# Holding back the last weight casts behind the shared weights, and one tile moved between cores

## What was changed

The casts that are left when the own tiles are through are issued only after the last stores of rows (`st_x`, `spill`) and the loads of two shared weights (`ld_s1`, `ld_s3`) have landed. Beside that, place 2 has 16 own tiles instead of 15, and place 3 has 52 prefix tiles and 12 own ones instead of 51 and 13. The counts of casts left over follow: 14, 12, 11 and 7 instead of 14, 12, 10 and 8.

```diff
-SPLIT = ((2, 19), (19, 17), (36, 15), (51, 13))
+SPLIT = ((2, 19), (19, 17), (36, 16), (52, 12))
...
                 root(t, mv4[:, t % 3, :], rn4[:, t % 3, :], s["ve4"], s["rs4"], s["nm4"])
 
+
+            pool.wait_ge(s["st_x"], 16 * NO)
+            for i in range(2):
+                pool.wait_ge(spill[i], 16 * len(range(i, NO, 2)))
+            pool.wait_ge(s["ld_s1"], 16)
+            pool.wait_ge(s["ld_s3"], 16)
             for n in p.casts(GT):
                 cast_next(n)
             pool.reg_mov(bound_x, NO * 128 - 1)
```

## The program it belongs to

```python
x = x + layernorm(attn(layernorm(x)))        # retention: q, k with rope and decay, v, gate, wo
x = x + layernorm(ffn(layernorm(x)))
# ffn:
weights, idx = gate(xf)                       # 2 of 16 experts
h = silu(xf @ We1[e] + be1[e]) * (xf @ We3[e] + be3[e])
y = sum over the 2 experts of weight * (h @ We2[e] + be2[e])
z = silu(xf @ ws1 + bs1) * (xf @ ws3 + bs3) @ ws2 + bs2
return y + z
```

## Where the time went without the edit

| | |
|---|---|
| time, median of 3 runs | 1422.61 us (1415.46 to 1423.06) |
| profiled execution, its own time | 1432.67 us |
| its span, slowest core (core 5) | 1431.0 us |
| spans of cores 0 to 3 | 1413.9, 1412.7, 1286.8, 1363.2 us |
| spans of cores 4 to 7 | 1430.4, 1431.0, 1314.0, 1417.4 us |
| core 5: TensorE, VectorE, ScalarE, GpSimd busy | 76%, 45%, 27%, 32% |
| core 5: expert cast, 1024.0 KB, median from issue to landing | 17.8 us |
| core 5: load of a shared weight, 2048.0 KB, the same | 81.5 us |
| core 4: its wait in the chain after the own tiles | 137.47 us from 583.40 |
| core 7: the same | 59.35 us from 816.76 |

### Its profile

How to read it: one execution, slowest core, us unless ns; L and a number is a source line. 1 busy time by engine, 2 the same in 40 slices (tenths; PEclk the granted TensorE clock), 3 DMA queues, 4 the chain that set the end, 5 groups by cost and what they waited for, 6 DMA issues and landing times.

```text
span 1431.0 us, 23000 instructions; the slowest of 8 cores (1286.8 to 1431.0 us)
## 1 busy us (share of the span) xinstructions
PE 1081.9 (76%) x7911; PEld 635.4 (44%) x7911; DVE 646.4 (45%) x1126; ACT 379.6 (27%) x534; POOL 451.1 (32%) x587
## 2 busy tenths in 40 slices
PE   0599999999699899981003999898879877789740
PEld 0255555555355455550002444775657554553210
DVE  1266765666365566651000582232323322236873
ACT  1122324353335344331001112332223222221111
POOL 2145543444254353544000001243324232312211
PEclk9999999999899999995555999999999988899975
DMA  7648988799889979789995005699999999707995
GB/s 154 122 96 173 154 157 109 113 146 129 144 117 134 154 154 140 116 130 172 119 198 128 1 1 206 222 324 342 324 325 327 336 334 326 246 6 254 297 285 169
DMA packets 64976, 264.05 MB, mean 185 GB/s; under 512 B 12397, under 2 KB 27501, under 8 KB 54786
## 3 DMA queue, kind: packets, MB, share of 16 engines
q0 software_dynamic: 34288, 185.29, 61.3%
q1 hardware_dynamic: 30546, 77.00, 17.4%
HBM read 302.70 MB, written 104.66 MB: 285 GB/s over the span
## 4 chain that ended last, share of the span: by engine, by line
PE 50%; DMA 25%; another core or an unknown queue 9%; DVE 6%; issue 5%; ACT 2%; POOL 1%; SPq 0%; DVEq 0%; ACTq 0%; POOLq 0%
PE PU L609 19%; DMA ydr<-y_sb,yix 9%; PE PU L841 7%; DMA out<-xo 6%; DMA xrow<-xln 6%; PE PU L621 4%; PE PS L855 4%; PE PU L782 3%; DMA wv_sb<-wv 3%; PE PU L676 3%; PE PT L598 2%; PE PS L782 2%; PE PO L855 2%; PE PS L631 1%
## 5 line engine op out<-in xcount | busy, mean ns | idle before, releaser
L841 PE MATMUL PU<-xT,wslot 128*128 128x256 bf16 (+1 forms) x2048 | 185.2, 253 | 0.7 <-ACT comb_fm L989 0.7
L841 PEld LDWEIGHTS PU<-xT,wslot 128*128 128x128 bf16 x2048 | 165.9, 100 | 26.5 <-issue 6.2
L598 PE MATMUL PT<-ident,xln 128*128 128x128 bf16 x424 | 34.3, 227 | 159.5 <-ACT xln L958 119.6
L609 PE MATMUL PU<-wk_sb,xfm 128*128 128x512 bf16 x576 | 135.2, 384 | 20.0 <-DMA wk_sb<-wk 20.0
L531 POOL DMA_INDIRECT wslot<-st,lix x32 | 32.0, 1001 | 363.5 <-DVE tix L1333 183.2
L609 PE MATMUL PU<-wv_sb,xfm 128*128 128x512 bf16 x576 | 135.4, 385 | 6.1 <-DMA wv_sb<-wv 6.1
L1387 DVE SCALAR_TENSOR_TENSOR he<-PU,wslot,sil 128x256 bf16<-128x256 f32 (+1 forms) x128 | 52.8, 421 | 167.6 <-ACT sil L1013 154.2
L1013 ACT ACTIVATE sil<-PU,wslot 128x256 bf16<-128x256 f32 (+1 forms) x128 | 52.9, 424 | 279.3 <-PE PU L841 251.9
L466 POOL TENSOR_TENSOR k_tm<-ropeA,ropeB 128x512 bf16<-128x512 f32 x72 | 91.1, 1266 | 83.7 <-DVE ropeB L1057 83.7
L598 PEld LDWEIGHTS PT<-ident,xln 128*128 128x128 bf16 x424 | 28.8, 101 | 173.2 <-issue 163.9
L855 PE MATMUL PS<-wslot,he 128*128 128x512 bf16 x264 | 77.5, 435 | 36.0 <-DVE he L1387 21.5
(11 more groups left out here) (224 smaller groups left out, 1781.1 us busy)
## 6 DMA issues: line engine op xcount, KB each, us to landing
st<-wpk POOLq DMA_DIRECT2D x48, 1024.0 KB, 17.8
xt<-x_all SPq DMA_DIRECT2D x36, 512.0 KB, 8.1
yg<-ydr SPq DMA_DIRECT2D x17, 1024.0 KB, 10.0
xscr<-xt SPq DMA_DIRECT2D x17, 512.0 KB, 15.8
xo<-xscr SPq DMA_DIRECT2D x17, 512.0 KB, 5.4
out<-xo SPq DMA_DIRECT2D x17, 512.0 KB, 6.5
sst<-ws POOLq DMA_DIRECT2D x6, 1024.0 KB, 12.3
ws_sb<-sst SPq DMA_DIRECT2D x3, 2048.0 KB, 81.5
```

Source lines behind the costliest of these rows:

```text
L598: last = pe.transpose(PT[:, c, :], src[:, c * 128:(c + 1) * 128], ident[:, :])
L609: last = pe.matmul(bank[:, :], xfm[:, pair, c, side * 128:(side + 1) * 128], wsb[w][:, c, hf * 512:(hf + 1) * 512], start=(c == 0), stop=( ...
L841: last = pe.matmul(PU[n % 3][:, l * 256:l * 256 + nt], w[:, l, c, ic * 128:(ic + 1) * 128], xT[:, k % 2, c, 0:nt], start=(c == 0), stop=(c ...
```

## A guess before measuring

Between own tiles and experts the DMA queues were taken as the bound. Holding the casts takes 82 us off core 5, as much off core 4, and the shift brings core 7 near 1340: 1341 us, range 1315 to 1375.

## On the chip

Change in run time: -2.8%.

The changed kernel takes 1380.18 us (median of 4 runs, 1373.89 to 1385.86), the kernel before 1420.7 us in the same runs: a ratio of 0.9719, 95% interval 0.9665 to 0.9772. The profiled execution took 1385.86 us, its span is 1384.3 us.

What follows compares the result with a forecast made beforehand.

Steps and rivals of the forecast that it cites:

- the sum: Core 5, own tiles to experts: router 85 to 90 us earlier, experts at 815 to 825, so 82 us off.
- The casts were to end near 793: Core 5's held-back casts start near 685; 12.6 MB at 117 GB/s takes 108 us, before the first gather.
- 170 to 220 GB/s from 634: Core 5 before the router: three 2 MB loads and last stores, some 8 MB, through by about 685 without the burst.
- 82 us off core 5: Core 5's whole gain from holding the casts; core 4, with 14 casts, should win as much.
- the loads of the shared weights and the last stores: Before core 5's router: these stand in the burst's traffic, in 680 to 720 with queues 0.99 busy at 117 GB/s.
- which has room: Tile shift: about one own tile and one expert load go from core 7 (1417.4) to core 6 (1314.0); core 7 near 1340.
- the held casts would land one after another: Twelve casts at 17.8 us take 214 us, end at 899, experts near 950, about 1464 us; slower overall had chance 0.03.

## Afterwards

### Why the prediction was wrong

It forecast 1341 us, 1315 to 1375, and 1380.18 us came. The change is two changes, and they pull apart: it holds back the last casts (transfers issued by GpSimd that turn float32 weights into bfloat16), and it moves a tile of tokens from place 3 (cores 3 and 7) to place 2 (cores 2 and 6), which is the new split. Holding the casts back alone brings 1421.53 us down to 1355.27 us. The new split alone changes nothing (ratio 1.0016). On top of the hold it costs 25 us: 1380.18 less 1355.27. **The main cause of the measured gain is that the burst of left-over casts no longer runs over the second-last store of rows, for which the last tile's normalisation and so the router (the matmuls that score the experts) wait: on core 5 the wait before it fell from 103.82 us to 14.62. The main cause that the gain is 40 us and not 66 is the sixteenth own tile of core 2, which is now the slowest.**

**Where the hold acts, the sum was right.** It put core 5's router at about 685 and the first experts at 815 to 825; they came at 683.58 and 817.77. The casts were to end near 793; the gather of expert weights that needs them went out at 782.53, some 10 us sooner. It had the loads and stores go through at 170 to 220 GB/s from 634; core 5's queues moved 139 GB/s in 626 to 650 and 234 in 650 to 665, and the last of the three loads had landed by 677. It took 82 us off core 5. Between the two profiles that core won 110 us, of which 91 are the earlier start and 15 shorter expert matmuls (361 us instead of 376); between the medians of several executions (1407.8 and 1420.9 us before, on two chips, and 1326.8 after) it won 81 to 94. The forecast is these 82 us taken off the kernel's median of 1422.61 us. Without cores 2 and 6 the slowest core of the changed kernel would be core 1, at a median of 1336.4 us.

**What the casts delayed was named too broadly.** The prediction spoke of the loads of the shared weights and the last stores. With the casts held only until the weights had landed, the kernel took 1374.95 and 1390.11 us, and the store took 55.3 us to land on core 5; held only until the stores had landed, it took 1360.88 us in its one execution. So it is the store that counts. The Trainium skill, "DMA: Bandwidth & Descriptors", section "Queues, rings and completion order", says that each DMA engine takes turns, packet by packet, between the queues that have work. The trace agrees as far as it goes: a store that left 6.09 us ahead of twelve casts on another queue took 55.3 us, so it was not let through first.

**The step that failed is the one that had no price: that the tile goes to core 6 (1314.0 us), "which has room".** Nothing was set against the added tile, and core 2, which gets one as well and which the hold hardly helps, was not spoken of.

- The hold gives cores 2 and 6 little before the router. With the old split core 2's router starts at 744.17 without the hold and at 744.8 with it, core 6's at 742.9 and 747.3. Core 2's store was put out at 723.71, ahead of its burst at 730.30, and took 16.35 us; with the hold it took 11.10 us, but was put out 5.9 us later. The views of core 2 in the kernel before show that there was no long wait to win. (With the new split core 6 does win: its router starts at 782.5 without the hold, at 771.0 with it.)
- The tile costs 57 to 59 us. With the hold in place, core 2 goes from a median of 1319.6 us to 1378.6, core 6 from 1294.2 to 1350.8. Core 2 by stage, from the instructions of its router (L776), shared expert (L788), experts (L847) and final combination (L893), with first and last start; first the hold with the old split:

```profile
L776 PE MATMUL PC<-gateT,Xln_fm x120: 169/174/177, 744.8 to 748.0; 128*128 128x16 bf16 x120
L788 PE MATMUL PS<-Xln_fm,ws_sb x168: 326/379/379, 756.0 to 856.6; 128*128 128x512 bf16 x128, 128*128 128x384 bf16 x40
L847 PE MATMUL PU<-xT,wslot x1920: 219/272/421, 862.8 to 1202.9; 128*128 128x256 bf16 x96, 128*128 128x128 bf16 x96
L893 PE MATMUL PS<-ws_sb,h_sh x64: 376/379/390, 1214.8 to 1277.5; 128*128 128x512 bf16 x64
```

and the changed kernel:

```profile
L776 PE MATMUL PC<-gateT,Xln_fm x128: 169/174/196, 773.6 to 778.7; 128*128 128x16 bf16 x128
L788 PE MATMUL PS<-Xln_fm,ws_sb x168: 376/379/379, 786.4 to 895.0; 128*128 128x512 bf16 x168
L847 PE MATMUL PU<-xT,wslot x1984: 219/272/421, 901.5 to 1257.6; 128*128 128x256 bf16 x103, 128*128 128x128 bf16 x96
L893 PE MATMUL PO<-ws_sb,h_sh x32: 379/379/390, 1275.9 to 1341.4; 128*128 128x512 bf16 x32
```

  The router starts 28.8 us later (an own tile, and a store that takes 16.44 us instead of 11.10). The last matmuls of the shared expert start 38.4 us later, that is 9.6 us more: they are now all 512 wide. The experts take 16.0 us longer (356.1 instead of 340.1, for one more load), and the rest of the span, to 1319.8 and 1384.3 us, 9.8 us longer: 64.2 of the 64.5 us between these two executions. Core 6, by the same lines, starts its router 23.7 us later and pays 11.0 and 6.5 us in the next two stages and 10.0 at the end.
- The profile of before showed core 2 at 1286.8 us, but executions of that kernel lie between 1277.7 and 1341.1 us on this core, and the hold alone gives 1319.6. With 58 us for the tile on top of 1286.8 the sum would have said 1345, still inside the range: one short span hid 33 us of the loss.

So the sum that was left out reads: a core at 1320 us with the hold, plus 58 us for a tile, is 1378 us. The other side of the move was seen rightly in sign, and it went further than needed: cores 3 and 7 fall by 54 and 39 us (medians 1353.5 to 1299.3 and 1323.5 to 1285.0).

**The rivals.** That the held casts would land one after another, 17.8 us each, and reach 899 did not come: the gather that needs them all went out at 782.53 on core 5. On core 2 the gather did wait for the casts for 12 us past its routing (869.84 after 858), but its experts started 6.5 us after the shared expert's last matmul began (6.1 before), so that was off its path. That core 2 is slow because, with the hold, all eight cores are in their expert stage at once is not borne out either: with the new split its median is 1382.8 us without the hold, with most cores late, and 1378.6 with it. Its expert matmuls did take longer with the hold alone than in the profile of before (340 us and 306), but those of core 6, which runs the same program, took less (319 and 337). On both cores the longer time goes with the lower clock in the late expert loads; here core 2 in the profile of before, then with the hold alone (the third-last column is the clock):

```profile
1140.00:1180.00 40.00, 35.22 (x407) 25.28 (x404) 13.94 (x30) 11.44 (x24) 9.82 (x10) 1.00 0.02 2
1140.00:1180.00 40.00, 31.30 (x324) 21.41 (x320) 10.78 (x24) 9.16 (x20) 11.70 (x12) 0.83 0.02 2
```

In the same stretch core 6 was at 0.83 before and at 1.00 with the hold alone; with the casts held for the weights only or for the stores only, core 2 was at 1.00 (309 and 319 us) and core 6 at 0.83 (341 and 338). What decides which core gets the lower clock stays open.

### What to carry to other kernels

A burst of bulk DMA can delay the small transfer that someone waits for (here 103.0 us on core 0, and 10.90 with the burst held back), even one that was put out first (55.3 us on core 5); let the burst wait for that transfer's landing, and check by the trace which of the transfers around it this is. When work is moved between cores, price it on the core that receives it, with all its later stages, and ask on that core whether the gain counted upon is there at all: read every place's chain, not the slowest core's. With a spread of 30 us or more between executions, a span from one profile is no level to add to.

### What the runs showed of the hardware

The same program of core 0 took 1325.7 us in one kernel and 1413.9 in another, and with it went whether a 256 KB store was put out 3.65 us ahead of 14 casts or 19.68 us behind them; it took 36.09 or 103.0 us to land, where the stores of this line have a median of 14.5 and 15.3. With the casts held back it took 10.90 us on this core.

Cores 2 and 6 ran the same code at different granted clocks in the last expert loads, where the queues are idle (the last three columns are clock, DMA share, GB/s; core 2, then core 6, both after the change):

```profile
1180.00:1220.00 40.00, 31.06 (x323) 21.70 (x322) 11.47 (x25) 9.09 (x20) 12.14 (x12) 0.84 0.03 3
1180.00:1220.00 40.00, 33.62 (x473) 28.65 (x478) 16.58 (x36) 14.98 (x30) 14.14 (x14) 1.00 0.03 2
```

Core 2 is at a mean of 0.84 and starts 323 matmuls in 40 us, core 6 stays at 2.4 GHz (1.00) and starts 473. In steps of one microsecond core 2 goes to and fro between the two levels: it is at 1.2 GHz (0.50) in 1180 to 1183 and again in 1197 to 1200, after TensorE had nothing to do from about 1194.8 to 1197, and at 2.4 GHz in between. Its mean had fallen at about 1125, as TensorE's busy time went from 8.91 us in 1110 to 1120 to 6.27 us in 1120 to 1130, and stayed at 0.84 for 100 us. In the kernel before it was the other way round: core 6 at 0.83 in 1120 to 1180, core 2 at 1.00. What decides it stays open.

Core 2 moved 405 GB/s in 900 to 950 before the change, while core 3 moved 1; after it both gathered and moved 330 and 340, with core 2's queues busy all the time in either case. The Trainium skill, "HBM Reference", section "Specifications (TRN2)", says that two cores share a memory domain's bandwidth and each gets about 358 GB/s when both stream; which cores make a pair no run here shows, and the numbers fit if cores 2 and 3 do.
